# Graph block with a routed expert layer: reordering the join's per-group chain, ten idle products in it, and 22 instead of 9 idle products ahead of the experts

**Profile.** One profiled execution on the slowest core, in us unless ns is written; L12 is line 12 of the kernel. 1 busy time (PEld: TensorE's weight loads), 2 busy tenths in 40 slices (PEclk: granted clock), 3 DMA queues, 4 the chain that ended last, 5 costly groups with the idle time before them and its releaser, 6 DMA issues. The chain is left out here.

```text
span 1755.5 us, 34229 instructions
## 1 busy us (share of the span) xinstructions
PE 1502.1 (86%) x9935; PEld 1213.3 (69%) x9935; DVE 821.2 (47%) x2055; ACT 593.8 (34%) x1620; POOL 999.1 (57%) x1006
## 2 busy tenths in 40 slices
PE   2896988888886899999999977764799999999977
PEld 2664645455544788877787755552799999999966
DVE  5686543444435665655555257762122222222258
ACT  1683322222221333333333126653223332333243
POOL 4365777777777777777777705556233333333212
PEclk8798999999997999999999987776899999999988
DMA  9666666666665455454555544445757567858375
GB/s 317 221 207 195 177 175 177 174 171 179 170 176 155 127 136 134 133 136 133 140 138 136 151 140 136 150 153 132 246 178 246 169 222 254 271 166 274 113 258 181
DMA packets 180095, 313.67 MB, mean 179 GB/s; under 512 B 24342, under 2 KB 119961, under 8 KB 179632
## 3 DMA queue, kind: packets, MB, share of 16 engines
q0 software_dynamic: 51872, 162.28, 32.8%
q1 hardware_dynamic: 125776, 148.21, 26.5%
q10 hardware_dynamic: 2400, 2.62, 0.5%
HBM read 315.57 MB, written 60.78 MB: 214 GB/s over the span
## 5 line engine op out<-in xcount | busy, mean ns | idle before, releaser
L735 POOL DMA_INDIRECT got<-table,idx x627 | 671.3, 1071 | 210.5 <-issue 151.8
L841 PE MATMUL bank<-got,onehot 128*128 128x264 bf16 x1881 | 293.7, 279 | 67.0 <-DMA got<-table,idx 65.9
L890 PE MATMUL bank<-region,kvz 128*128 128x264 bf16 x2352 | 305.9, 275 | 0.0
L1708 POOL DMA_INDIRECT moe_d<-region,goal x114 | 111.8, 981 | 296.1 <-DVE region L1930 282.0
L841 PEld LDWEIGHTS bank<-got,onehot 128*128 128x128 bf16 x1881 | 173.1, 98 | 153.8 <-DMA got<-table,idx 98.1
L890 PEld LDWEIGHTS bank<-region,kvz 128*128 128x128 bf16 x2352 | 226.6, 98 | 28.4
L1668 ACT ACTIVATE region<-bank,b1T 128x128 f32<-128x128 f32 x456 | 130.4, 368 | 327.9 <-PE bank L1580 327.9
L768 ACT CAST kvz<-bank 128x392 bf16<-128x392 f32 x256 | 124.5, 486 | 286.1 <-PE bank L879 285.3
L1930 DVE TENSOR_TENSOR region<-bank,b_bc 128x256 f32<-128x256 f32 x114 | 48.4, 425 | 328.8 <-PE bank L1590 328.8
L850 PE MATMUL bank<-kvz,region 128*128 128x512 f32 x392 | 182.5, 610 | 6.6 <-DVEq L966 6.2
L1698 POOL DMA_INDIRECT slots_x<-region,slot x98 | 97.6, 996 | 109.5 <-ACT region L1631 66.4
(11 more groups left out here) (288 smaller groups left out, 2086.5 us busy)
## 6 DMA issues: line engine op xcount, KB each, us to landing
region<-in_L_ffn_w SPq DMA_DIRECT2D x115, 512.0 KB
kvz<-in_L_ffn_w SPq DMA_DIRECT2D x113, 512.0 KB
region<-slots_x SPq DMA_DIRECT2D x114, 128.5 KB, 3.5
region<-xnT_d SPq DMA_DIRECT2D x98, 128.0 KB, 2.4
region<-moe_d SPq DMA_DIRECT2D x24, 512.0 KB, 5.0
got<-table,idx POOLq DMA_INDIRECT x627, 3.3
table<-region SPq DMA_DIRECT2D x6, 1386.0 KB, 5.5
xnT_d<-xnT SPq DMA_DIRECT2D x49, 128.0 KB
```

The costliest lines, as they stand in the source:

```text
L735: pool.indirect_dma_start(got[:, i, :, :].rearrange("p q c -> p (q c)"), None, table, bass.IndirectOffsetOnAxis(ap=idx[:, u, i:i + 1], axis=0)
L841: m = pe.matmul(bank[u][:, 0:ROW], onehot[:, i, :], got[:, i, q, :], start=i == 0 and q == 0, stop=i == SLICES - 1 and q == PARTS - 1)
L890: m = pe.matmul(bank[4 + u][:, 0:ROW], pair_counts[u][:, t, :], parts[:, t, q, :], start=t == 0 and q == 0, stop=t == TILES - 1 and q == P ...
L1708: pool.indirect_dma_start(moe_d, bass.IndirectOffsetOnAxis(ap=goal[:, m, :], axis=0), res[:, m % 4, :], None, bounds_check=2 * TILES * P - ...
```

**Timings so far.**

- median of three runs: 1760.04 us
- the profiled execution: 1757.2 us, span 1755.5 us
- PE / DVE / ACT / POOL busy: 1502.1 / 821.2 / 593.8 / 999.1 us
- granted TensorE clock in 1150 to 1170 us, 1170 to 1190 us: 0.66, 0.74
- granted TensorE clock in 1190 to 1210 us, 1230 to 1250 us: 0.50, 0.64
- granted TensorE clock in 1250 to 1600 us (the experts): 1.00
- group logits on VectorE, first and last start: 1055.2 us, 1197.0 us
- 98 scatters of the join: mean on POOL, first and last start: 996 ns, 1062.6 us, 1225.8 us

**Computes.**

```
xn = layernorm(x)                                      # x: 6250 x 256, f32
x  = x + gat(xn, edges) + mix(xn)                      # 106250 edges, 8 heads; 8 mixing heads of 64
r  = layernorm(x)                                      # "row2" in the kernel
gate_logits = r @ gate_w + gate_b                      # 16 experts
topk_vals, topk_idx = top_k(gate_logits, 2);  topk_w = softmax(topk_vals)
h = relu(einsum('sh,ehf->sef', r, w1) + b1)            # 256 -> 512, all experts
expert_out = einsum('sef,efh->seh', h, w2) + b2        # 512 -> 256
moe = sum(topk_w * expert_out[topk_idx])
x = x + layernorm(r + moe) * gamma + beta
```

**Patch.** On VectorE, `invert(g + 1)` moves from behind `choose(g)` into it, right behind `both_ready`. The wait for the scatters of the group before, which stood ahead of the slot arithmetic, moves behind it and behind the shares; the two copies into `stage_x` and the cast to `slot` follow it. On ScalarE, three places are staged ahead of `root`, two behind it, then comes the exponential; the last two places of a group are staged inside the next group, one ahead of each of the first two turned copies. On TensorE, ten products of 128x128 by 128x256 (f32) into an unused bank stand behind the first turn of each group but the last. Ahead of the experts there are 22 products of 128x128 by 128x512 instead of 9.

```
-                WARM = 9
+                WARM = 22
...
+                        def keep_going(n):
+
+                            for _ in range(n):
+                                pe.matmul(bank[5][:, 0:C], ident[:, :], gamma_bc[:, :], start=True, stop=True)
...
                             for i in range(G):
                                 turn(g, i)
+                                if i == 0 and left > 0:
+                                    keep_going(10)
                                 if left > 0 and i + 2 < G:
                                     mix(g + 1, i + 2)
...
+                        SOON, LATER = G // 2, G - 2
+
+                        def group(g, first, more):
                             act.wait_ge(scaled, g + 1)
                             normed(g, 0)
                             normed(g, 1)
                             for i in range(G):
+                                if not first and LATER + i < G:
+                                    stage_(g - 1, (LATER + i,))
                                 if i + 2 < G:
                                     normed(g, i + 2)
                                 act.wait_ge(row2_turned, g * G + i + 1)
                                 act.copy(row2T[:, i % 2, :], bank[2 + i % 2][:, 0:C]).then_inc(row2T_ready, 1)
+                            stage_(g, range(SOON))
                             if more:
                                 root(g + 1)
-                            stage_(g, range(G // 2 + 1))
+                            stage_(g, range(SOON, LATER))
                             act.wait_ge(e_in, g + 1)
                             act.activation(gap[:, :], gap[:, :], ACT.Exp).then_inc(e_out, 1)
-                            stage_(g, range(G // 2 + 1, G))
...
                             dve.sem_inc(both_ready, 1)
-                            if not starts(g):
-                                for i in range(G):
-                                    dve.wait_ge(sent[i], 32 * g + COUNTED)
-                            for q in range(2):
-                                chosen.go(dve.tensor_copy(stage_x[:, :, q, C], dest[:, :, q]))
+                            if not last_group:
+                                invert(g + 1)
                             dve.wait_ge(ranked, g + 1)
...
-                            chosen.done(dve.tensor_copy(slot[:, :, :], slot_f[:, :, :]))
-                            chosen.done(dve.tensor_scalar(dest[:, :, :], dest[:, :, :], float(2 * P * G), None, ALU.add))
-                            dve.sem_inc(meta_ready, 1)
-
                             dve.wait_ge(e_out, g + 1)
...
+                            if not starts(g):
+                                for i in range(G):
+                                    dve.wait_ge(sent[i], 32 * g + COUNTED)
+                            chosen.go(dve.tensor_copy(slot[:, :, :], slot_f[:, :, :]))
+                            for q in range(2):
+                                chosen.go(dve.tensor_copy(stage_x[:, :, q, C], dest[:, :, q]))
+                            dve.wait_ge(ch_dve, chosen.base + chosen.n)
+                            dve.sem_inc(meta_ready, 1)
+                            chosen.done(dve.tensor_scalar(dest[:, :, :], dest[:, :, :], float(2 * P * G), None, ALU.add))
...
                             spread_of(g + 1)
                             choose(g)
-                            invert(g + 1)
```

More of the change, by code:

```diff
@@ L1635, in normed @@
                                            bias=off[:, i:i + 1], scale=rs[:, i:i + 1]).then_inc(row2_ready, 1)
-                        def group(g, more):
+                        SOON, LATER = G // 2, G - 2
+                        def group(g, first, more):
                             act.wait_ge(scaled, g + 1)
@@ L1645, in group @@
                                 act.copy(row2T[:, i % 2, :], bank[2 + i % 2][:, 0:C]).then_inc(row2T_ready, 1)
+                            stage_(g, range(SOON))
                             if more:
                                 root(g + 1)
-                            stage_(g, range(G // 2 + 1))
+                            stage_(g, range(SOON, LATER))
                             act.wait_ge(e_in, g + 1)
                             act.activation(gap[:, :], gap[:, :], ACT.Exp).then_inc(e_out, 1)
-                            stage_(g, range(G // 2 + 1, G))
                         root(0)
-                        group(0, True)
+                        group(0, True, True)
                         with act.Fori(1, GROUPS - 1) as g:
-                            group(g, True)
-                        group(GROUPS - 1, False)
+                            group(g, False, True)
+                        group(GROUPS - 1, False, False)
+                        stage_(GROUPS - 1, range(LATER, G))
                         e_reg = act.alloc_register("expert_act")
@@ L1855, in choose @@
                                 chosen.go(dve.tensor_copy(share_f[:, bass.ds(g * G + q * TILES, G)], duo[:, q, :]))
-                            assert chosen.n == CHOICE, chosen.n
-                            chosen.at(chosen.base + CHOICE)
+                            if not starts(g):
[7 more added lines that the diff above has]
+                            chosen.done(dve.tensor_scalar(dest[:, :, :], dest[:, :, :], float(2 * P * G), None, ALU.add))
+                            assert chosen.n == CHOICE + (0 if last_group else INVERT), chosen.n
+                            chosen.at(chosen.base + chosen.n)
                         share_f = share[:, :, :].rearrange("p q t -> p (q t)")
```

**Predicted.** TensorE was taken to set the pace in a middle group, ScalarE's chain between groups. Terms summed to +1 us (clock stays up) or +12 us (falls); +5 us was taken: 1765 us, range 1754 to 1776.

**After the run.** Run time stayed within half a per cent, up by 0.25%.

The changed kernel took 1765.15 us, the median of 19 runs (1758.88 to 1769.01). The kernel before, in as many runs beside it, took 1760.04 us (1751.13 to 1766.31). The ratio is 1.0025, with a 95% interval of 1.0015 to 1.0036: slower by some 4.4 us. The profiled execution took 1765.84 us, with a span of 1764.1 us against 1755.5 us, so this pair of traces is 8.6 us apart, some 4 us more than the timed difference.

A forecast was written before the change was run, and what follows sets the result against it.

The forecast's parts named there:

- clock stays up through the idle gap: Join: TensorE's clock stays high over 3.2 us of idle time; +1 us in each of four groups, sum +1 us.
- it falls: Join: the clock drops in the idle gap, half the idle products run at half speed; +3.3 us a group, sum +12 us.
- The middle groups: Four join groups: idle products delay the mixing product, warm tiles give back 0.7 us; +1 us or +3.3 us each.
- VectorE's path: VectorE in the join gains only some 0.3 us, because it now waits for the exponential ahead of the slots.
- The first group: First group of the join: 3 us added to the time.
- The sixth group: Sixth group of the join: the late scatter no longer holds the scale, -0.6 to -2.9 us.
- The last group: Last group of the join: its slots come 1.3 us earlier.
- The 22 products ahead of the experts: Ahead of the experts: thirteen more warm-up products of 1.04 us fill the 14.2 us gap, sparing about 2 us of low clock.

The follow-up runs named there:

- the last two experiments: Changed kernel with the exponential ahead of two stagings: without the join's idle products 1754.32 us, ratio 0.9979; with all ten 1760.73 us, ratio 1.0013.

**Why the prediction came out as it did.**

The main cause of the 4.4 us is the ten idle products behind the first turn of each group. Without them, and with all the rest of the change, the kernel stood at a ratio of 0.9995 (0.9981 to 1.0009) to the kernel before, and with them at 1.0025 (1.0015 to 1.0036). They stand in TensorE's queue ahead of the mixing product that VectorE needs next, and take 5.6 to 7.2 us in a middle group, of which the wait for the bank hides only about 3 us. The Trainium skill ("TensorE: Matmul & The Clock Gate", Part 3, The mechanism) says that products start and end in program order; the trace agrees, as the mixing product begins (1123.57 us) only when the last idle one is ending (1123.73 us), although its bank was free 2.3 us earlier.

Point by point:

- **The forecast** was 1765 us, a small loss; the time was 1765.15 us. The sum had ends of +1 us (clock stays up through the idle gap) and +12 us (it falls), and +5 us was picked between them. The sign and its cause, idle products ahead of the product that is waited for, were right. That the figure was met so closely is luck: several terms missed, and their errors were of both signs.
- **The middle groups.** They grew by 1.1 us each (25.0 against 23.9 us), the +1 us that I had for a clock that stays up. That agreement is chance, because the clock did not stay up. It was at its lower level at the first turn in three of the four groups, after idle gaps of 2.0 to 3.4 us, and fell 0.3 us behind the turn in the fourth, and for this case I had +3.3 us. Two sizes in it were wrong. I had priced the twenty records of the idle products at 0.26 to 0.30 us each at the high clock, and half of them at twice that, some 8 us in all. They took 4.64 us in the first group, nearly all at the high clock, and 6.5 us in the mean of the middle groups. And the tiles behind them gave back 1.2 us instead of 0.7: the third tile's add was 2.3 us later than before in the mean, the last tile's 1.1 us.
- **VectorE's path.** I expected it 0.3 us earlier, with the wait for the exponential already counted. It is 0.85 us later: the sweep starts 9.6 us behind the logits in the run without idle products, against 8.8 us before. I had priced that wait too low: VectorE waits up to 0.92 us for the exponential, and with the exponential ahead of two stagings the sweep began 8.7 us behind the logits, as before the change. This is where the 1.8 us of the earlier turn went. With the idle products removed TensorE waited 2.96 us for VectorE's bank, and the reordering came out at nothing.
- **The first group.** I put +3 us. It grew by 4.6 us (logits 19.4 us behind the first group's gathered statistics, against 14.8 us), since there the turn came no earlier and nothing hid the idle products. Without them it took 14.8 us again.
- **The sixth group,** where a late scatter had held the scale: -0.6 to -2.9 us expected, -3.2 us in the trace (24.8 against 28.0 us between logits). The scale no longer waited: the first turn began 7.5 us behind the logits instead of 13.5. But only a part of the gain is from this. Without the idle products the group took 26.8 us, so some 2 us of it came with them, as VectorE's later start (11.7 us behind the logits) hid them and the tiles behind ran at the high clock.
- **The last group** was to have its slots 1.3 us earlier. They were not: 29.1 us behind the sixth group's logits against 29.2 us before, because the cast to slots now waits 3.01 us for the scatters of the group before. The first idle product ahead of the experts came 1.0 us earlier (34.7 us against 35.7 us), but the experts wait for their rows. The last scatter began no earlier (47.1 us against 47.2 us), and the first expert product came 61.0 us behind the sixth group's logits, against 59.3 us before: +1.8 us. In the run without the ten idle products it was 58.5 us; the cause of this difference is open.
- **The 22 products ahead of the experts.** I expected them to fill the 14.2 us gap almost exactly, at 1.04 us each. They ended 5.82 us early, for two reasons. 1.04 us was the mean of a row that had begun at the low clock, and at the high clock a product took 0.86 us, which makes 2.4 us in thirteen. And the first expert product came 2.7 us later behind the first idle one. Of the 2 us to be spared, 1.35 us stand in this pair of traces, but with these products alone it was 0.13 us in the trace, and the ratio 1.0003 (0.9990 to 1.0017): no gain is shown.

The ten products alone, without the reordering, cost 18.8 us (ratio 1.0107). So the reordering is worth nothing by itself and, with the 22 products, some 14 us under the idle products (1.0107 less 1.0025): it moves the turn ahead of VectorE's wait and makes room for a part of them. With three products instead of ten, which take 2.8 us where TensorE waits for the bank, the kernel stood at 0.9962.

**What to carry to other kernels.**

Idle products cost nothing only as long as nothing behind them in the queue is ready. Measure the wait at their place with the products taken out (here 2.96 us), and put in no more than fill it: in the whole kernel three were free and ten cost 5.3 us. Where nothing waits, even three are paid for: the first group grew by 1.6 us with them. When one operand of a join is made ready earlier, look at which other one then ends the wait; here it was a bank freed by the engine whose order had been changed. Price a filler product from a row at the clock at which it will run. And look at the terms one by one even when the sum is met: here it was met with an agreement by chance in its largest term.

**What the runs showed of the hardware.**

- The granted clock need not fall in an idle gap. In one middle group of the run without idle products it stood at 1.00 through the 3.38 us in which TensorE did nothing, and fell to 0.50, the lower of its two levels (1.2 GHz), 0.1 us behind the start of the turn. In the group shown of the changed kernel it fell 0.6 us before the turn, 2.6 us into the gap. In the changed kernel it was back at 1.00 2.8 to 6.0 us behind the first turn, under products without a pause. The Trainium skill ("TensorE: Matmul & The Clock Gate", Part 1, What's actually happening) puts it that the throttled state is the default and activity releases it; the return under the idle products agrees.
- Twenty records of the same ten idle products took from 4.64 us (first group) to 7.20 us (from 1067.14 us on) in one execution, by where the clock stood: they started 0.22 us apart at the high level and 0.43 us apart at the lower one. The length of a group varied with it by up to some 4 us from group to group, more than the 0.9 us that the last two experiments were to tell apart.
